# One field of an embedding tower looked up by TensorE products, 121 gathers of 31 fields in place of 126 of 32

## The chip, the cores and the metric

One core of a Trainium2 chip runs the whole program. The metric is the device time of one execution in microseconds; for the kernel before it is the median of three runs. The program is written by hand, one instruction stream per engine, with semaphores between them: PE (TensorE), DVE (VectorE), ACT (ScalarE), POOL (GpSimd) and SP (SyncE, here only an issuer of DMAs).

## What is computed

```python
e = stack([tbl_f[ids[:, f]] for f in range(32)], axis=1)   # 512 samples x 32 fields x 256, float32
z = einsum("bnd,bmd->bnm", e, e)[:, i < j]                 # 496 dots of a sample's fields
h = concatenate([z, dense_ctx], axis=1)                    # 496 + 16 features
h = maximum(h @ W_top1 + b_top1, 0)                        # 512
h = maximum(h @ W_top2 + b_top2, 0)                        # 256
y = h @ W_top3                                             # 512 x 1
```

The tables have 1000, 1250 or 12500 rows of 256 float32 (1 KB a row). On the host they are joined into one, `tables`, and the kernel adds each field's start to its ids. Table 31, the last field's, has 1000 rows.

## The kernel before

Four samples make a group: 4 x 32 rows fill the 128 partitions. There are 128 groups. For each group POOL gathers 128 rows by an indirect DMA into one of 16 buffers (`rows`, L170); it may reuse a buffer when the group that lay there is transposed (L169). PE transposes the group's 256 columns in two products with the identity (`xt_ps`, L185), VectorE or ScalarE copies two groups at a time from PSUM to `xt` (L308 the even pairs, L372 the odd ones), and PE multiplies the group with itself, two products that accumulate (`gram_ps`, L192). The dots of each sample lie on a 32x32 block of the diagonal; VectorE (samples 0 and 1) and ScalarE (2 and 3) copy them into `z` with eight small copies each per eight groups (L116). PE's order is always transpositions of a pair, then the gram products of the pair before.

When 32 groups (128 samples, a block) are done, PE computes the tower for them: the first layer of 32 products (L237), the second of 8 (L248), the last of 2 (L256), in pieces between the pairs of the next block. After the last block they come one after another, behind the last dots. PE, VectorE and ScalarE run blocks in a loop; POOL and SP have their whole stream written out.

Two groups out of 128, numbers 114 and 115, aren't gathered by POOL: SP fetches their 256 rows one at a time, with the row's number loaded into a register, 32 numbers per load (L138), and a multiplication to bytes ahead of each DMA (L144). SP also loads the weights during the first groups (L132, L134). At the start VectorE adds the table starts to the ids (L293) and makes the sums for SP (L298). A product in float32 stands in the trace as two records of PE.

## Time and profile before

| | us |
|---|---|
| median of 3 runs | 182.27 (180.78 to 182.51) |
| the profiled execution | 182.05 |
| its span | 180.2 |
| PE busy | 140.7 |
| POOL busy | 120.4 |
| DVE busy | 61.1 |
| ACT busy | 59.3 |

The profile is one execution. Busy time is the time in which an engine has an instruction at work; the span is from the first to the last instruction. The page also has slices of the span, a chain followed back from the last instruction, and groups of instructions by source line; further views are the list of waits, the timeline and the busy time in chosen stretches. All times start at the span's start. "issue" means that an engine waited for nothing that the profile shows.

### The profile page before, as it was taken

The page shows a single profiled execution, that of the slowest core. Times are in us where ns is not written, and L with a number is a line of the kernel's source. Part 1 is how long each engine was busy: PE and PEld are TensorE (multiplying, and loading weights), DVE is VectorE, ACT ScalarE, POOL GpSimd, SP SyncE. Part 2 cuts the span into 40 slices and gives each one's busy share as a digit, 9 for nine tenths or more (in the row PEclk, how much of TensorE's full clock was granted, in tenths as well). Part 3 has the DMA queues.
Part 4 walks back from the last instruction along what each step waited for, and adds up shares of the span by engine and source line. Part 5 has one row for each costly group of instructions (what it writes and reads, how often), then busy time and mean ns, then how long its engine had stood idle before and what let it go on. Part 6 is the DMA issues. An engine that isn't in the chain of part 4 may idle for free.

```text
span 180.2 us, 3918 instructions
## 1 busy us (share of the span) xinstructions
PE 140.7 (78%) x1104; PEld 125.3 (70%) x1104; DVE 61.1 (34%) x184; ACT 59.3 (33%) x185; POOL 120.4 (67%) x132
## 2 busy tenths in 40 slices
PE   0376567766789999766699999766699998885995
PEld 0155447645589999545499998555499998863993
DVE  1101615143231265352321275261411276376002
ACT  2011505232241164441331255351321345266010
POOL 4777777777777777777777777777777777750000
PEclk9999999999999999999999999999999999999699
DMA  0368973333333333343343333333334333330000
GB/s 16 95 222 250 317 238 104 110 108 102 119 106 111 108 105 117 99 113 105 102 118 96 114 103 106 117 96 115 106 101 117 95 117 103 101 114 6 0 0 0
DMA packets 8593, 19.69 MB, mean 109 GB/s; under 512 B 2594, under 2 KB 3490, under 8 KB 8580
## 3 DMA queue, kind: packets, MB, share of 16 engines
q0 software_dynamic: 6048, 16.52, 31.5%
q1 hardware_dynamic: 2388, 3.02, 5.0%
q8 instruction: 4, 0.07, 0.1%
q14 instruction: 9, 0.07, 0.1%
q10 hardware_dynamic: 144, 0.00, 0.0%
HBM read 19.54 MB, written 0.00 MB: 108 GB/s over the span
## 4 chain that ended last, share of the span: by engine, by line
PE 46%; POOL 29%; DMA 11%; issue 10%; DVE 1%; ACT 1%
POOL rows L170 29%; PE gram_ps L192 16%; PE act_ps L237 13%; DMA rows<-tables,idx 10%; PE xt_ps L185 8%; PE dve_ps L237 4%; PE act_ps L248 2%; PE dve_ps L248 2%; PE act_ps L256 1%; DMA ids_sb<-ids 1%; ACT z L116 1%; DVE z L116 1%; ACT xt L393 0%; DVE h L342 0%; DVE idx L293 0%
## 5 line engine op out<-in xcount | busy, mean ns | idle before, releaser
L170 POOL DMA_INDIRECT rows<-tables,idx x126 | 119.7, 950 | 39.9 <-issue 30.2
L185 PE MATMUL xt_ps<-ident,rows 128*128 128x128 f32 x252 | 48.3, 292 | 33.0 <-DMA rows<-tables,idx 32.9
L192 PE MATMUL gram_ps<-xt 128*128 128x128 f32 x512 | 69.6, 279 | 2.7 <-ACT xt L372 2.1
L192 PEld LDWEIGHTS gram_ps<-xt 128*128 128x128 f32 x512 | 63.0, 194 | 4.3 <-ACT xt L372 2.8
L185 PEld LDWEIGHTS xt_ps<-ident,rows 128*128 128x128 f32 x252 | 28.1, 143 | 45.1 <-DMA rows<-tables,idx 36.5
L308 DVE COPY xt<-xt_ps 128x512 f32<-128x512 f32 x32 | 22.1, 692 | 85.4 <-PE xt_ps L185 85.3
L116 ACT COPY z<-gram_ps 32x64 f32 (+5 forms) x136 | 34.8, 256 | 38.1 <-PE gram_ps L192 36.7
L116 DVE COPY z<-gram_ps 32x64 f32 (+5 forms) x136 | 34.5, 254 | 6.7 <-PE gram_ps L192 5.1
L372 ACT COPY xt<-xt_ps 128x512 f32<-128x512 f32 x31 | 18.1, 585 | 53.6 <-PE xt_ps L185 53.3
L237 PE MATMUL act_ps<-z,w_sb 128*128 (+1 forms) x192 | 23.8, 286 | 1.9 <-DVE z L116 1.9
L237 PEld LDWEIGHTS act_ps<-z,w_sb 128*128 128x128 f32 x192 | 23.1, 201 | 2.3 <-DVE z L116 2.0
L399 ACT ACTIVATE h<-act_ps,vec_sb 128x128 f32<-128x128 f32 x12 | 3.5, 366 | 22.8 <-PE act_ps L237 22.8
L237 PE MATMUL dve_ps<-z,w_sb 128*128 (+1 forms) x64 | 7.8, 275 | 0.0
L237 PEld LDWEIGHTS dve_ps<-z,w_sb 128*128 128x128 f32 x64 | 7.5, 192 | 0.0
L336 DVE TENSOR_SCALAR h<-dve_ps,vec_sb 128x128 f32<-128x128 f32 x4 | 1.4, 351 | 14.8 <-PE dve_ps L237 14.8
L248 PE MATMUL act_ps<-h,w_sb 128*128 128x128 f32 x32 | 4.3, 276 | 0.0
L248 PE MATMUL dve_ps<-h,w_sb 128*128 128x128 f32 x32 | 4.2, 275 | 0.0
L248 PEld LDWEIGHTS act_ps<-h,w_sb 128*128 128x128 f32 x32 | 3.9, 192 | 0.0
L342 DVE TENSOR_SCALAR h<-dve_ps,vec_sb 128x128 f32<-128x128 f32 x4 | 1.4, 350 | 7.4 <-PE dve_ps L248 7.4
L248 PEld LDWEIGHTS dve_ps<-h,w_sb 128*128 128x128 f32 x32 | 3.9, 192 | 0.0
L256 PE MATMUL act_ps<-h,vec_sb 128*1 128x128 f32 x16 | 2.6, 272 | 0.1
L406 ACT ACTIVATE h<-act_ps,vec_sb 128x128 f32<-128x128 f32 x4 | 1.5, 368 | 1.9 <-PE act_ps L248 1.8
(15 smaller groups left out, 6.9 us busy)
## 6 DMA issues: line engine op xcount, KB each, us to landing
sp_rows<-tables SPq DMA_DIRECT2D x256, 1.0 KB
w_sb<-w SPq DMA_DIRECT2D x8, 256.0 KB, 3.7
rows<-tables,idx POOLq DMA_INDIRECT x126, 2.8
w_sb<-w SPq DMA_DIRECT2D x1, 512.0 KB, 5.5
ids_sb<-ids SPq DMA_DIRECT2D x1, 64.5 KB, 1.9
z<-dense SPq DMA_DIRECT2D x1, 64.0 KB, 2.0
vec_sb<-vectors ACTq DMA_DIRECT2D x1, 4.0 KB, 1.8
sp_ids_sb<-sp_ids SPq DMA_DIRECT2D x1, 2.0 KB
```

The source lines that it names most:

```text
L116: last = copy(z_by_quad[FIELDS * jq:FIELDS * (jq + 1), q, bass.ds(first, count), lo:SLOTS], gram_ps[FIELDS * q:FIELDS * (q + 1), half, at: ...
L170: pool.indirect_dma_start(rows[:, g % STEP, :], None, tables, bass.IndirectOffsetOnAxis(idx[:, g:g + 1], 0)).then_inc(rows_landed[g % STEP ...
L185: last = nc.tensor.transpose(xt_ps[:, bank, place, P * k:P * (k + 1)], x[:, P * k:P * (k + 1)], ident[:])
L192: last = nc.tensor.matmul(gram_ps[:, n // HALF, n % HALF, :], x, x, start=(k == 0), stop=(k == CHUNKS - 1))
L237: last = nc.tensor.matmul(h1_ps[m], w1_sb[:, s, P * m:P * (m + 1)], z[:, s, bass.ds(col, BLOCK)], start=(s == 0), stop=(s == SLOTS - 1))
L248: last = nc.tensor.matmul(h2_ps[m], w2_sb[:, k, P * m:P * (m + 1)], h1[:, k, :], start=(k == 0), stop=(k == N1 - 1))
L256: last = nc.tensor.matmul(y_ps[:, :], w3[:, m:m + 1], h2[:, m, :], start=(m == 0), stop=(m == N2 - 1))
L308: nc.vector.tensor_copy(xt[:, 0], xt_ps[:, 0]).then_inc(xt_dve, 1)
L336: nc.vector.tensor_scalar(h1[:, m, :], h1_ps[m], b1[:, m:m + 1], 0.0, ALU.add, ALU.max).then_inc(h1_dve, 1)
L372: nc.scalar.copy(xt[:, 1], xt_ps[:, 1]).then_inc(xt_act, 1)
L399: last = nc.scalar.activation(h1[:, m, :], h1_ps[m], ACT.Relu, bias=b1[:, m:m + 1])
L406: nc.scalar.activation(h2[:, 0, :], h2_ps[0], ACT.Relu, bias=b2[:, 0:1]).then_inc(h2_act, 1)
```

## The change

Field 31 is no longer gathered. Its table is loaded whole (1000 rows as 125 partitions x 8 chunks x 256, two DMAs from ScalarE's queue). VectorE makes a mask for each chunk: entry (partition p, sample s) is 1 if sample s asks for row 8p + c (L406). PE multiplies the table's chunk with the mask, eight chunks by two halves of the columns, accumulated in two PSUM banks (L256): the result is field 31's row of all 512 samples, already transposed. It is copied to `hot_xt`, and ScalarE places four samples' columns into each group's `xt` (`place_hot`, L489).

The other 31 fields of four samples take 124 partitions. The four free partitions of each fetch take one field of the last group of the block, so 31 fetches bring 32 groups; four blocks make 124 fetches. Three of them (43, 84, 119) are fetched row by row, 352 rows by SP and 32 by ScalarE; POOL gathers the other 121. The shared columns of each fetch go to `last_xt` by a small copy (`copy_shared`, L194), the own ones to `xt` by a copy of 124 of 128 columns (`copy_own`, L187); VectorE does both for every pair, only the last fetch's copies are ScalarE's. The ring has 24 buffers in place of 16. Row numbers for the single rows are turned into bytes by one VectorE operation ahead of all (L400). The weights are loaded by ScalarE's queue. The dot copies of eight groups are spread over three pairs (3, 3 and 2 of eight). Seventeen idle transpositions of the identity stand ahead of the last block's tower. The loops of PE, VectorE and ScalarE are written out.

PE's stream begins with the look-up. Before:

```order
L174 UNCONDITIONAL_BRANCH
L185 MATMUL xt_ps<-ident,rows 128x128 x8
L192 MATMUL gram_ps<-xt 128x128 x4
L185 MATMUL xt_ps<-ident,rows 128x128 x4
L192 MATMUL gram_ps<-xt 128x128 x4
```

With the change (`act_ps` and `dve_ps` are the two banks that hold the looked-up columns):

```order
L247 UNCONDITIONAL_BRANCH
L256 MATMUL act_ps<-mask,hot_sb 128x512
L256 MATMUL dve_ps<-mask,hot_sb 128x512
...
L272 MATMUL xt_ps<-ident,rows 128x128 x8
L283 MATMUL gram_ps<-xt 128x128 x4
L272 MATMUL xt_ps<-ident,rows 128x128 x4
```

The two rows of L256 come eight times: sixteen products of 512 columns stand ahead of the first transposition.

SP's stream around its first register load, before (the last two rows alternate from there, 32 of each up to the next load):

```order
L132 DMA w_sb<-w 128x512 x8
L134 DMA w_sb<-w 128x4x256
L138 TENSOR_LOAD sp_idx
L144 ISA
L144 DMA sp_rows<-tables 1x256
```

and with the change:

```order
L217 DMA ids_sb<-ids 128x248
L218 DMA single_sb<-single_ids 1x768
L198 TENSOR_LOAD row_at
L203 DMA single_rows<-tables 1x1024 x32
L198 TENSOR_LOAD row_at
```

The register operation (ISA) ahead of each DMA is gone; the loads of weights ahead of the rows are gone too, and there are 11 register loads of 32 numbers in place of 8.

VectorE's stream at the end of the last block, before:

```order
L116 COPY z<-gram_ps 32x8x7
L116 COPY z<-gram_ps 32x8x8 x3
L308 COPY xt<-xt_ps 128x512
L116 COPY z<-gram_ps 32x4x7
L116 COPY z<-gram_ps 32x4x8 x3
L116 COPY z<-gram_ps 32x4x7
L116 COPY z<-gram_ps 32x4x8 x3
L330 COPY xt<-xt_ps 128x256
```

and with the change:

```order
L194 COPY last_xt<-xt_ps 128x8 x2
L187 COPY xt<-xt_ps 128x16x31
L180 COPY z<-gram_ps 32x8x7
L180 COPY z<-gram_ps 32x8x8 x3
L180 COPY z<-gram_ps 32x8x7
L180 COPY z<-gram_ps 32x8x8 x3
L194 COPY last_xt<-xt_ps 128x8
L187 COPY xt<-xt_ps 128x8x31
L180 COPY z<-gram_ps 32x4x7
L180 COPY z<-gram_ps 32x4x8 x3
```

The copy of the last but one fetch now stands behind eight dot copies of 32x8 elements.

```diff
-STEP = 16
+LOOKED_UP = FIELDS - 1
+HOT_CHUNKS = 8
+BLOCK_FETCHES = BLOCK_GROUPS - 1
+FETCHES = BLOCKS * BLOCK_FETCHES
+OWN = QUADS * LOOKED_UP
+PAIRS = FETCHES // 2
+RING = 24
+OCTET = 8
+SINGLE = (43, 84, 119)
+SP_ROWS = 352
+ACT_ROWS = P * len(SINGLE) - SP_ROWS
+ACT_ROW_PAIRS = range(20, 36)
+LOAD = 32
...
+IDLE_PASSES = 17
+def dots_by_pair():
+    at = {}
+    for octet in range(GROUPS // OCTET - 1):
+        first = next(pair for pair in range(PAIRS + 2) if groups_by(pair - 2) >= OCTET * (octet + 1))
+        for n, part in enumerate(((0, 3), (3, 6), (6, 8))):
+            at.setdefault(first + n, []).append((octet, part))
+    return at
+BLOCK_READY = {b: 1 + max(pair for pair, work in DOTS_AT.items()
+                          for octet, _ in work if octet == (b + 1) * BLOCK_GROUPS // OCTET - 1)
+               for b in range(BLOCKS - 1)}
...
+        def copy_own(copy, bank, places):
+            return copy(
+                xt[:, bank, places].rearrange("p l k q f -> p (l k) q f")[:, :, :, 0:LOOKED_UP],
+                xt_ps[:, bank, places, :, 0:OWN].rearrange("p l k (q f) -> p (l k) q f", q=QUADS))
+        def copy_shared(copy, bank, place, fetch):
+            b, field = divmod(fetch, BLOCK_FETCHES)
+            return copy(last_xt[:, b % 2, :, :, field], xt_ps[:, bank, place, :, OWN:P])
+        def fetch_rows(engine, kind, lo, hi):
+            _, starts = nc.values_load_multi_w_load_instructions(
+                row_at[:, lo:hi], engines=[kind], min_val=0, max_val=(tables.shape[0] - 1) * ROW_BYTES,
+                skip_runtime_bounds_check_because="each DMA checks its own address against the table's end")
+            for n, start in enumerate(starts):
+                at, p = divmod(lo + n, P)
+                yield engine.dma_start(single_u8[p:p + 1, at, :], tables_u8[bass.ds(start, ROW_BYTES)]
+                                       ).then_inc(single_landed[at], 16)
...
-            for at in range(0, SP_ROWS, SP_LOAD):
-                for n, row_id in enumerate(row_ids):
-                    group, p = divmod(at + n, P)
-                    sp.dma_start(sp_rows[p:p + 1, group, :],
-                                 tables[bass.ds(row_id, 1), :]
-                                 ).then_inc(sp_rows_landed[group], 16)
+            sp.dma_start(single_sb[:], single_ids).then_inc(single_loaded, 16)
+            sp.wait_ge(row_at_ready, 1)
+            for lo in range(0, SP_ROWS, LOAD):
+                for _ in fetch_rows(sp, mybir.EngineType.SP, lo, min(lo + LOAD, SP_ROWS)):
+                    pass
...
+            nc.gpsimd.iota(hot_number_i[:], pattern=[[1, HOT_CHUNKS]], base=0,
+                           channel_multiplier=HOT_CHUNKS).then_inc(numbered, 1)
...
-            for g in range(GROUPS):
-                if g in SP_GROUPS:
-                    continue
+            for n, fetch in enumerate(GATHERED):
+                if n == RING:
+                    pool.wait_ge(idx_ready, 2)
+                if n >= RING:
+                    pool.wait_ge(transposed, GATHERED[n - RING] + 1)
+                pool.indirect_dma_start(rows[:, n % RING, :], None, tables,
+                                        bass.IndirectOffsetOnAxis(idx[:, fetch:fetch + 1], 0)
+                                        ).then_inc(rows_landed[n % RING], 16)
...
+            def look_up():
+                for c in range(HOT_CHUNKS):
+                    if c % (HOT_CHUNKS // 2) == 0:
+                        pe.wait_ge(hot_loaded[c // (HOT_CHUNKS // 2)], 16)
+                    pe.wait_ge(mask_ready, c + 1)
+                    for k in range(CHUNKS):
+                        last = nc.tensor.matmul(hot_ps[k], hot_sb[0:hot_rows, c, P * k:P * (k + 1)],
+                                                mask[0:hot_rows, c, :],
+                                                start=(c == 0), stop=(c == HOT_CHUNKS - 1))
+                        if c == HOT_CHUNKS - 1:
+                            last.then_inc(looked_up, 1)
...
+            def gram_group(g, group_xt):
+                octet = g // OCTET
+                if g % OCTET == 0 and octet >= 2:
+                    pe.wait_ge(z_dve, octet - 1)
+                    pe.wait_ge(z_act, octet - 1)
+                for k in range(CHUNKS):
+            def gram_last(b):
+                pe.wait_ge(hot_placed_last, b + 1)
+                gram_group(BLOCK_GROUPS * (b + 1) - 1, last_xt[:, b % 2])
+            def gram_pair(pair):
+                pe.wait_ge(xt_ready, pair + 1)
+                pe.wait_ge(hot_placed, pair + 1)
+                for place in range(2):
+                    fetch = 2 * pair + place
+                    gram_group(group_of(fetch), xt[:, pair % 2, place])
+                    if (fetch + 1) % BLOCK_FETCHES == 0:
+                        gram_last(fetch // BLOCK_FETCHES)
...
-                transpose_group(s, STEP - 2, 1, 0)
-                gram_pair(s, PAIRS - 2)
-                transpose_group(s, STEP - 1, 0, 0)
-                pe.wait_ge(xt_act, PAIRS // 2 * (s + 1))
-                gram_group(STEP - 2, 1, 0)
-                pe.wait_ge(xt_dve, PAIRS // 2 * (s + 1) + 1)
-                gram_group(STEP - 1, 0, 0).then_inc(gram_done, 1)
+            look_up()
+            pe.wait_ge(ident_ready, 1)
+            transpose_pair(0)
+            for pair in range(1, PAIRS - 1):
+                transpose_pair(pair)
+                gram_pair(pair - 1)
+                mlp_at(pair)
+            gram_pair(PAIRS - 2)
+            transpose_fetch(FETCHES - 2, 1, 0)
+            pe.wait_ge(xt_ready, PAIRS)
+            pe.wait_ge(hot_placed, PAIRS)
+            gram_group(group_of(FETCHES - 2), xt[:, 1, 0])
+            transpose_fetch(FETCHES - 1, 0, 0)
+            pe.wait_ge(xt_act, 1)
+            pe.wait_ge(hot_placed, PAIRS + 1)
+            gram_group(group_of(FETCHES - 1), xt[:, 0, 0])
+            pe.wait_ge(xt_act, 2)
+            gram_last(BLOCKS - 1)
+            for _ in range(IDLE_PASSES):
+                nc.tensor.transpose(xt_ps[:, 1, 0, 0, :], ident[:], ident[:])
+            b = BLOCKS - 1
+            h1_first(b)
...
+            nc.vector.tensor_copy(hot_number[:], hot_number_i[:]).then_inc(number_ready, 1)
+            dve.wait_ge(number_ready, 1)
+            dve.wait_ge(hot_ids_loaded, 16)
+            for c in range(HOT_CHUNKS):
+                nc.vector.tensor_scalar(mask[0:hot_rows, c, :], hot_ids_sb[0:hot_rows, :],
+                                        hot_number[0:hot_rows, c:c + 1], None, ALU.is_equal).then_inc(mask_ready, 1)
+            dve.wait_ge(looked_up, CHUNKS)
+            nc.vector.tensor_copy(hot_xt[:, 1, :], hot_ps[1]).then_inc(hot_dve, 1)
+            def copy_pair(pair):
+                dve.wait_ge(transposed, 2 * pair + 2)
+                for place in range(2):
+                    copy_shared(nc.vector.tensor_copy, pair % 2, place, 2 * pair + place)
+                copy_own(nc.vector.tensor_copy, pair % 2, slice(0, 2)).then_inc(xt_ready, 1)
+            def dots_at(pair):
+                for octet, part in DOTS_AT.get(pair, ()):
+                    last = dots(OCTET * octet, OCTET, part)
+                    if part[1] == 8:
+                        last.then_inc(z_dve, 1)
...
+            for pair in range(PAIRS - 1):
+                copy_pair(pair)
+                if pair == 2:
+                    dve.wait_ge(vec_loaded, 16)
+                dots_at(pair)
+                mlp_at(pair)
+            dots_at(PAIRS - 1)
+            dots_at(PAIRS)
+            octet = GROUPS - OCTET
+            dve.wait_ge(transposed, FETCHES - 1)
+            copy_shared(nc.vector.tensor_copy, 1, 0, FETCHES - 2)
+            copy_own(nc.vector.tensor_copy, 1, slice(0, 1)).then_inc(xt_ready, 1)
+            dots(octet, OCTET // 2, (0, 8))
+            dots(octet + OCTET // 2, OCTET // 2, (0, 8)).then_inc(z_dve, 1)
...
+            act.dma_start(hot_ids_sb[0:hot_rows, :], hot_ids.to_broadcast([hot_rows, BATCH])
+                          ).then_inc(hot_ids_loaded, 16)
+            hot_by_row = hot_table.rearrange("(p c) d -> p c d", c=HOT_CHUNKS)
+            for n in range(2):
+                half = slice(n * HOT_CHUNKS // 2, (n + 1) * HOT_CHUNKS // 2)
+                act.dma_start(hot_sb[0:hot_rows, half, :], hot_by_row[:, half, :]).then_inc(hot_loaded[n], 16)
+            def place_hot(pair):
+                if pair >= 2:
+                    act.wait_ge(gram_done, groups_by(pair - 2))
+                for place in range(2):
+                    s = QUADS * group_of(2 * pair + place)
+                    last = nc.scalar.copy(xt[:, pair % 2, place, :, :, LOOKED_UP], hot_xt[:, :, s:s + QUADS])
+                last.then_inc(hot_placed, 1)
+            def place_hot_last(b):
+                if b >= 2:
+                    act.wait_ge(gram_done, BLOCK_GROUPS * (b - 1))
+                s = QUADS * (BLOCK_GROUPS * (b + 1) - 1)
+                nc.scalar.copy(last_xt[:, b % 2, :, :, LOOKED_UP], hot_xt[:, :, s:s + QUADS]
+            def load_weights(pair):
+                if pair < SLOTS:
+                    act.wait_ge(transposed, 2 * pair + 2)
+                    act.dma_start(w1_sb[:, pair, :], w1[:, pair, :]).then_inc(w1_loaded, 16)
+            act.wait_ge(hot_act, 1)
+            act.wait_ge(hot_dve, 1)
+            place_hot(0)
+            place_hot_last(0)
+            for pair in range(PAIRS - 1):
+                if pair + 1 < PAIRS - 1:
+                    place_hot(pair + 1)
+                if 2 * pair % BLOCK_FETCHES in (6, 7) and pair > BLOCK_FETCHES // 2:
+                    place_hot_last(2 * pair // BLOCK_FETCHES)
+                load_weights(pair)
+                if pair == 2:
+                    act.wait_ge(vec_loaded, 16)
+                dots_at(pair)
+                mlp_at(pair)
+                some_rows(pair)
...
+            dots(octet, OCTET // 2, (0, 4))
+            act.wait_ge(transposed, FETCHES)
+            copy_own(nc.scalar.copy, 0, slice(0, 1)).then_inc(xt_act, 1)
+            copy_shared(nc.scalar.copy, 0, 0, FETCHES - 1).then_inc(xt_act, 1)
+            dots(octet, OCTET // 2, (4, 8))
+            dots(octet + OCTET // 2, OCTET // 2, (0, 8)).then_inc(z_act, 1)
...
+    for fetch in range(FETCHES):
+        b, shared_field = divmod(fetch, BLOCK_FETCHES)
+        sample[:OWN, fetch] = QUADS * group_of(fetch) + np.arange(OWN) // LOOKED_UP
+        field[:OWN, fetch] = np.arange(OWN) % LOOKED_UP
+        sample[OWN:, fetch] = BLOCK * (b + 1) - QUADS + np.arange(QUADS)
+        field[OWN:, fetch] = shared_field
```

## Rows read from the trace of the kernel before

**Rows 1.** The page: busy us, share and instructions of each engine; POOL's slices.
```profile
PE 140.7 (78%) x1104; PEld 125.3 (70%) x1104; DVE 61.1 (34%) x184; ACT 59.3 (33%) x185; POOL 120.4 (67%) x132
POOL 4777777777777777777777777777777777750000
```

**Rows 2.** The page: the chain that ended last, by engine.
```profile
PE 46%; POOL 29%; DMA 11%; issue 10%; DVE 1%; ACT 1%
```

**Rows 3.** The list of waits: us in total, times, longest us.
```profile
PE xt_ps L185 <- DMA rows<-tables,idx: 32.9, 38, 6.4
POOL rows L170 <- issue: 30.2, 99, 0.3
POOL rows L170 <- PE xt_ps L185: 7.9, 26, 0.3
```

**Rows 4.** The timeline of POOL: start us, us, what, and the idle time before.
```profile
3.19 1.20 POOL L170 DMA_INDIRECT rows<-tables,idx  x1 [1.71 <-DVE idx L293]
4.70 0.95 POOL L170 DMA_INDIRECT rows<-tables,idx  x1 [0.30 <-issue]
...
160.08 0.95 POOL L170 DMA_INDIRECT rows<-tables,idx  x1 [0.30 <-issue]
```

**Rows 5.** DMA issues: KB each, median us from issue to landing.
```profile
w_sb<-w SPq DMA_DIRECT2D x8, 256.0 KB, 3.7
w_sb<-w SPq DMA_DIRECT2D x1, 512.0 KB, 5.5
ids_sb<-ids SPq DMA_DIRECT2D x1, 64.5 KB, 1.9
```

**Rows 6.** The timeline of VectorE at the start.
```profile
3.01 0.41 DVE L298 CUSTOM_DVE_ANT_0 sp_idx<-sp_ids_sb 1x512 uint16<-1x512 uint16 x1
```

**Rows 7.** Groups by line and form: busy us, mean ns, idle before.
```profile
L308 DVE COPY xt<-xt_ps 128x512 f32<-128x512 f32 x32 | 22.1, 692 | 85.4 <-PE xt_ps L185 85.3
L116 DVE COPY z<-gram_ps 32x64 f32 x72 | 18.9, 262 | 1.0
L330 DVE COPY xt<-xt_ps 128x256 f32<-128x256 f32 x1 | 0.4, 425 | 0.0
```

**Rows 8.** PE with work queued: a tower piece, two pairs of transpositions.
```profile
51.59 5.43 PE act_ps L237 x48
67.65 0.47 PEld L185 LDWEIGHTS xt_ps<-ident,rows 128*128 128x128 f32 x4
68.98 0.47 PEld L185 LDWEIGHTS xt_ps<-ident,rows 128*128 128x128 f32 x4
```

**Rows 9.** The timeline of PE: the first pair of gram products.
```profile
10.52 1.92 PE L192 MATMUL gram_ps<-xt 128*128 128x128 f32 x8
```

**Rows 10.** SP's single rows: the timeline; then L144 and L138, duration min/median/max.
```profile
23.61 122.20 SPq L144 DMA_DIRECT2D sp_rows<-tables  x256
...
L144 SPq FUSED_REGOPS  x256: 37/37/51, 23.5 to 145.5; - x128
L144 SPq MOVE sp_rows<-tables x256: 29/29/37, 23.6 to 145.5; - x128
L138 SPq TENSOR_LOAD <-sp_idx x8: 2072/2127/2350, 21.4 to 130.3; - x8
```

**Rows 11.** The timeline of the tail, all engines.
```profile
162.92 0.44 PE L185 MATMUL xt_ps<-ident,rows 128*128 128x128 f32 x2
163.95 1.16 PE L192 MATMUL gram_ps<-xt 128*128 128x128 f32 x8 [0.59 <-ACT xt L393]
165.14 1.75 ACT L116 COPY z<-gram_ps 32x28 f32<-32x28 f32 x8 [1.25 <-PE gram_ps L192]
173.76 1.95 PE L237 MATMUL dve_ps<-z,w_sb 128*128 128x128 f32 x16
178.40 0.28 DVE L347 COPY y_row<-act_ps 1x128 f32<-1x128 f32 x1 [0.47 <-PE act_ps L256]
```

**Rows 12.** Windows: busy us (instructions) of each engine, PE's granted clock, DMA share.
```profile
167.00:172.00 5.00, 5.00 (x33) 5.00 (x34) 0.00 (x0) 0.00 (x0) 0.00 (x0) 0.72 0.00 0
```

More of the change, by code:

```diff
@@ L287, in _ @@
+            pe.wait_ge(xt_act, 1)
[7 more added lines that the diff above has]
+            h1_first(b)
+            for m in range(1, N1):
+                h1_part(b, m)
+            h2_all(b)
+            y_all(b)
         @block.vector
```

411 lines of the change are left out of this document (199 added, 212 removed).

## The prediction

> **What bounds the kernel now.** I read the page first. PE is the busiest engine (140.7 of 180.2 us), POOL has 120.4 us but its slices stand at 7 from the second to the thirty-fifth [rows 1]. The chain of waits gives PE 46% and POOL 29% [rows 2], so the share of busy time doesn't settle it. The list of waits does: PE waits 32.9 us for landed gathers, while POOL's idle time is nearly all "issue", and its waits for PE never exceed 0.3 us, the same gap that stands ahead of every gather [rows 3]. In POOL's timeline the second gather starts at 4.70 and the 126th at 160.08 [rows 4]: 155.38 us for 124 steps, **1.253 us each**, without a break. So POOL sets the pace, and the rest is a head of 3.2 us and a tail from 160.08 to 180.25.
>
> **Fewer gathers.** 121 in place of 126, of the same 128x256 form: 5 x 1.253 = -6.27 us.
>
> **The head.** The numbers that the first gather needs come in one load of 124 KB, not 64.5 KB. 64.5 KB landed in 1.9 us and 256 KB in 3.7 [rows 5]. On that line 60 KB more cost 0.6 us, but 3.7 was measured among other transfers; the lower bound is 0, and I take +0.3. POOL's new iota lies in front of the 1.7 us that it waits for the numbers anyway; if iota took longer than about 1 us it would show one for one.
>
> **The masks.** VectorE makes eight masks of 512 elements, from SBUF to SBUF, while POOL gathers. Before, VectorE touches SBUF alone beside one gather only: the one at 3.19 took 1.20 us instead of 0.95, next to the address sum at 3.01 [rows 4, 6]. That is 0.25 us, perhaps from being first. Lower bound 0; upper bound the whole time of the masks, 8 x 0.69 by the 512-element copy from PSUM [rows 7] = 5.5 us. I take two disturbed gathers, +0.5, because that row is the only one of this kind.
>
> **The products with the masks** stand ahead of every transposition on PE: 16 of 512 columns, two records each. A 128-column record takes 5.43/48 = 0.113 us [rows 8], so 32 x 4 x 0.113 = 14.5 us at full clock; at the start gram products ran at about half speed (1.92 us for the eight records at 10.52, 1.16 at 163.95) [rows 9, 11], which adds some 2 us, and 14 more if it lasted throughout. The table (two loads of 500 KB) and the numbers (250 KB) land in series by 0.8 + 3.7 + 5.5 + 5.5 = 15.5 us at the latest [rows 5], the first half by 10. Half the products remain then: the look-up ends near 25 us. What hides it is the ring of 24 buffers: POOL first asks for one back at about 4 + 24 x 1.253 = 34 us. Up to some 33 us it costs POOL nothing; beyond, it costs one for one.
>
> **Catching up.** The first gram then runs near 27.5 us (hot copy, pair copy), not at 10.5: 17 us behind. A pair of fetches costs PE 1.33 us (transpositions at 67.65 and 68.98 [rows 8]). VectorE now copies every pair. From 692 ns at 512 elements and 425 at 256 [rows 7] a copy costs 158 ns + 1.04 ns an element: two shared ones of 8 elements 0.33, the own one of 496 elements 0.68, together 1.01 us; with its eight dot copies of 0.262 us per four pairs 1.53 us a pair. POOL needs 2.506 us for one. The first 15.5 pairs win back 15 us. A later block of 31 fetches lasts 38.8 us and holds five pairs with a piece of the tower (1.33 + 16 x 0.113 = 3.1 us) and 10.5 without: 15.7 + 16.1, 7 us won, three times. 36 us against 17: PE is with POOL again before the end, and I cost this at 0. ScalarE's small copies into xt (about 0.17 each) start when the gram two pairs back is done, beside PE's next 1.33 us: 0 as well. The weight loads move from SP to ScalarE and to 26 to 41 us; they are needed from pair 20, near 55 us: 0.
>
> **The single rows.** SP now fetches 352 rows, not 256, and a late one stops PE. The 256 took 122.20 us with 7 register loads of 2.13 us between them [rows 10]: (122.2 - 14.9)/255 = 0.421 us a row. The register operation of 37 ns ahead of each is gone. If only its own time goes, 0.384; the first of them starts at 23.5 and the first MOVE at 23.6, so a gap of its own length seems to go with it: 0.347, which I take. Start near 4.0, first load 2.1, 351 x 0.347 + 10 x 2.13 = 143.1, landing 1.9: 151.1 us. Fetch 119 is wanted behind the gather with number 117, at 4.0 + 116 x 1.253 + 2.84 = 152.2. A micro-second of room: 0. Fetch 84 (256 rows, about 111.4) comes 1.5 us after its turn, which stops PE, not POOL, and is caught up.
>
> **The tail**, from the start L of the last gather. Before [rows 11]: transposition L + 2.84, dots out at 166.89 = L + 6.81, the tower's first layer 166.99 to 175.71 = 8.72 us, y copied at 178.40. After: fetch 121 is transposed at L + 0.33 to 0.77, copied by VectorE to 1.8; then VectorE's order has eight dot copies (2.1) before fetch 122's copy (0.6), at L + 4.5; its gram 0.58, and only behind it the last transposition 0.44, L + 5.5; ScalarE's copy 0.42 by L330's row; two grams 1.16, L + 7.1; last dots 1.75, L + 8.8. That is 2.0 later than before. Against it stand the 17 idle transpositions: TensorE's granted clock was 0.72 from 167 to 172 [rows 12], that is 1.2 GHz for part of it, after a stretch with little on PE. At the loop's rate the first layer's 64 records take 7.24 us, 1.5 less. The idle ones (17 x 0.11 = 1.9 us) lie beside the last dots. The reversed last products cost 0.1. Tail: +2.0 - 1.5 + 0.1 = +0.6; without the clock +2.1, with PE early enough to spare the dot copies' delay -1.
>
> **Sum.** -6.27 + 0.3 + 0.5 + 0.6 = -4.87: a span of 175.4 us against 180.25. The profiled execution took 182.05 us, 1.8 more than its span; it lies 0.2 below the median of the three runs, 182.27. So **177.2 us**.
>
> **Rivals.**
> A, the other side: the single rows come late. With 0.384 us a row the last lands at 6.1 + 134.8 + 21.3 + 1.9 = 164.1, 12 us after its turn, and everything behind fetch 119 shifts: about 189 us. Every 10 ns a row are 3.5 us; above 0.365 us the gain is gone. For it: 1.1 us of room. Against it: the gap that goes with the operation. 10%.
> B: VectorE can't win back the 17 us. If the strided small copies cost 0.25 and the own one 0.9, a pair costs 1.92 and the gain is 9 + 3 x 2.9 = 18 us, just enough; at 2.0 it is 14, 3 us short, and the end of the gathers no longer decides: 180 to 184 us. For it: no 8-element copy is in the trace. 12%.
> C: POOL stands still while masks are made. At 0.35 us a mask, half the PSUM copy, that is 2.8 us in place of 0.5: 179.5 us. For it: the 1.20 us gather; against: the row may show only a first gather. 12%.
> The Trainium skill's page "SBUF — State Buffer", section "Who interferes with whom", says that VectorE in a two-port mode, which its scalar operations between SBUF tensors can enter, holds the port pair it shares with GpSimd for the whole instruction, and that gather descriptors can't be written meanwhile. By it the masks would cost their full length, and the sum would be that of C; no operation of that kind stands in the trace before.
> D: the change doesn't do what it says, since the step of a gather grows beside 1.25 MB of loads, the look-up lasts past 33 us, or the clock falls in spite of the idle passes: each +1 to +4 us. 6%.
>
> **Chances.** Forecast 60%, its own range 175.0 to 179.0. I call under 1% of 182.27 no change, about what a measurement of this kernel can tell. Faster (below 180.4): the forecast, C, and parts of B and D, 74%. Same: most of B, 12%. Slower (over 184.1): A and the rest, 14%. The range of 175.0 to 183.0 leaves out A, the end of B and what is better than the forecast's low end.
>
> **What would show it.** POOL: first gather near 3.5, 121 of them at 1.253, the last at about 154.6; gathers longer than 0.95 us between 5 and 10 us speak for C. PE: look-up over near 25 us, its waits turning from copies to landed rows before 80 us; if not, B. SP: the last row issued before 149 us; PE waiting for single_rows at fetch 119 by more than 1 us is A. Tail: VectorE's copy of fetch 122 about 4.5 us after the last gather's start, clock 1.0 up to the end, first layer 7.2 us. A first gather later than 4, or a POOL gap over 0.4, would make the sum wrong at its root.

## The result and the profile after

The changed kernel takes **180.29 us** (median of 16 executions, 179.45 to 181.6), the kernel before 182.34 (16 executions, 180.74 to 182.72): a ratio of **0.990**, 95% interval 0.9874 to 0.9927. The prediction had 177.2 us. The direction is right and the size is not: a gain of 1% where 2.8% was expected. The profiled execution took 179.64 us with a span of 177.8 us, against 182.05 and 180.25 before. Ratios leave out the slow executions, which lie more than 1.5% above the fastest of their kernel; medians and ranges keep them.

From the page of the changed kernel: busy time of each engine, POOL's slices and the chain by engine, as in [rows 1, 2].

```profile
PE 149.7 (84%) x1145; PEld 131.6 (74%) x1145; DVE 93.0 (52%) x351; ACT 60.1 (34%) x280; POOL 115.9 (65%) x128
POOL 1777777777777777777777777777777777720000
PE 59%; DMA 17%; POOL 12%; DVE 5%; issue 5%; ACTq 0%; ACT 0%
```

POOL's share of the chain fell from 29% to 12%, PE's rose from 46% to 59%. Where the gathers still stand on the chain and where not is told by time, not by the shares. POOL's timeline of the changed kernel (start us, us, what, idle before), to be held against [rows 4]:

```profile
5.13 1.10 POOL L243 DMA_INDIRECT rows<-tables,idx  x1 [3.56 <-DVE idx L394]
6.54 0.95 POOL L243 DMA_INDIRECT rows<-tables,idx  x1 [0.30 <-issue]
7.79 1.25 POOL L243 DMA_INDIRECT rows<-tables,idx  x1 [0.30 <-issue]
9.34 1.19 POOL L243 DMA_INDIRECT rows<-tables,idx  x1 [0.30 <-issue]
...
155.88 0.94 POOL L243 DMA_INDIRECT rows<-tables,idx  x1 [0.30 <-issue]
```

The last gather starts at 155.88, only 4.20 us earlier than before, though five gathers of 1.253 are gone. The first one starts at 5.13 and no longer at 3.19 (1.94 us), because the numbers landed late; DMA issues (KB, us to landing):

```profile
ids_sb<-ids SPq DMA_DIRECT2D x1, 124.0 KB, 3.9
```

Two gathers take 1.25 and 1.19 us in place of 0.95. VectorE's timeline has the masks beside them:

```profile
6.78 3.32 DVE L406 TENSOR_SCALAR mask<-hot_ids_sb,hot_number 125x512 f32<-125x512 int32 x8
```

The next lines show the end, from all engines' timeline. L = 155.88 is the start of the last gather.

```profile
138.73 0.44 PE L272 MATMUL xt_ps<-ident,rows 128*128 128x128 f32 x2 [0.40 <-DMA rows<-tables,idx]
143.01 1.95 PE L313 MATMUL act_ps<-z,w_sb 128*128 128x128 f32 x16
146.13 1.95 PE L313 MATMUL dve_ps<-z,w_sb 128*128 128x128 f32 x16
150.57 1.06 PE L336 MATMUL act_ps<-h,w_sb 128*128 128x128 f32 x8
155.11 0.72 PE L348 MATMUL dve_ps<-h,vec_sb 128*1 128x128 f32 x4
157.15 0.60 PE L272 MATMUL xt_ps<-ident,rows 128*128 128x128 f32 x4
157.79 0.24 DVE L194 COPY last_xt<-xt_ps 128x8 f32<-128x8 f32 x2 [0.32 <-PE xt_ps L272]
158.52 2.15 DVE L180 COPY z<-gram_ps 32x56 f32<-32x56 f32 x8
159.66 0.38 PE L272 MATMUL xt_ps<-ident,rows 128*128 128x128 f32 x2
160.79 0.41 DVE L187 COPY xt<-xt_ps 128x248 f32<-128x248 f32 x1
161.80 0.38 PE L272 MATMUL xt_ps<-ident,rows 128*128 128x128 f32 x2
163.83 1.77 DVE L180 COPY z<-gram_ps 32x28 f32<-32x28 f32 x8 [1.01 <-PE gram_ps L283]
165.71 2.02 PE L313 MATMUL act_ps<-z,w_sb 128*128 128x128 f32 x16
171.14 1.95 PE L313 MATMUL dve_ps<-z,w_sb 128*128 128x128 f32 x16
175.99 0.28 DVE L439 COPY y_row<-dve_ps 1x128 f32<-1x128 f32 x1 [0.69 <-PE dve_ps L348]
```

The third block's tower (L313, L336, L348) ends on PE at 155.8, just as the last gather starts. The pair of fetches 120 and 121 (pair 60) is transposed at 157.15 (L + 1.27) and VectorE's copy of it starts at 157.79 (L + 1.91), fetch 122 at 159.66 (its rows were there at about L - 1.25 + 2.84 = 157.5), fetch 123 at 161.80 (rows at 158.7). From L to the copy of y this kernel needs 20.11 us; before it was 178.40 - 160.08 = 18.32 [rows 11]. So 1.79 us more.

Windows of the changed kernel (busy us and instructions of PE, PEld, DVE, ACT, POOL; then PE's granted clock, DMA share, GB/s):

```profile
136.00:160.00 24.00, 23.59 (x205) 22.36 (x204) 14.01 (x54) 10.11 (x46) 15.95 (x17) 1.00 0.35 102
169.00:172.00 3.00, 3.00 (x29) 3.00 (x28) 0.35 (x1) 0.37 (x1) 0.00 (x0) 1.00 0.00 0
```

PE is busy 23.59 of the 24 us up to 160: its last wait for landed rows is 0.40 us at 138.73, for fetch 105. From there to 160 PE works without a pause, and no later gather holds it up. The clock stands at 1.00 in the tail, where it was 0.72 [rows 12].

### The profile page after: what moved, and what is told of

Read it like the earlier page. It is cut to its first block, busy times and chain, and to the rows that moved or that the text cites. A ratio compares the mean times of both kernels' runs of the same rounds, so it can differ in the third digit from the quotient of the medians.

```text
span 177.8 us, 3970 instructions
## 1 busy us (share of the span) xinstructions
PE 149.7 (84%) x1145; PEld 131.6 (74%) x1145; DVE 93.0 (52%) x351; ACT 60.1 (34%) x280; POOL 115.9 (65%) x128
## 4 chain that ended last, share of the span: by engine, by line
PE 59%; DMA 17%; POOL 12%; DVE 5%; issue 5%; ACTq 0%; ACT 0%
PE gram_ps L283 20%; DMA rows<-tables,idx 12%; POOL rows L243 12%; PE xt_ps L272 10%; PE dve_ps L313 7%; PE act_ps L313 6%; DMA hot_sb<-hot_table 5%; PE act_ps L256 5%; PE dve_ps L256 4%; PE act_ps L336 2%; PE dve_ps L336 2%; DVE z L180 2%; DVE xt L187 2%; PE dve_ps L348 1%; PE xt_ps L382 1%
## 5 line engine op out<-in xcount | busy, mean ns | idle before, releaser
L489 ACT COPY xt<-hot_xt 128x8 f32<-128x8 f32 x122 | 18.4, 202 | 78.4 <-PE gram_ps L283 77.2
L187 DVE COPY xt<-xt_ps 128x496 f32<-128x496 f32 (+1 forms) x62 | 40.9, 660 | 0.0
L194 DVE COPY last_xt<-xt_ps 128x8 f32<-128x8 f32 x123 | 15.0, 166 | 49.2 <-PE xt_ps L272 48.5
L180 DVE COPY z<-gram_ps 32x64 f32<-32x64 f32 (+3 forms) x136 | 34.2, 251 | 3.1 <-PE gram_ps L283 1.0
L180 ACT COPY z<-gram_ps 32x64 f32<-32x64 f32 (+3 forms) x136 | 34.6, 254 | 2.8 <-issue 0.3
L256 PE MATMUL act_ps<-mask,hot_sb 125*128 125x512 f32 x16 | 9.5, 676 | 10.2 <-DMA hot_sb<-hot_table 10.2
L313 PE MATMUL act_ps<-z,w_sb 128*128 128x128 f32 x128 | 15.7, 276 | 0.1
L313 PE MATMUL dve_ps<-z,w_sb 128*128 128x128 f32 x128 | 15.6, 275 | 0.0
L313 PEld LDWEIGHTS act_ps<-z,w_sb 128*128 128x128 f32 x128 | 14.9, 192 | 0.3 <-DVE z L180 0.3
L313 PEld LDWEIGHTS dve_ps<-z,w_sb 128*128 128x128 f32 x128 | 14.9, 192 | 0.0
L256 PEld LDWEIGHTS act_ps<-mask,hot_sb 125*128 125x128 f32 x16 | 3.5, 224 | 14.1 <-DMA hot_sb<-hot_table 10.2
L256 PE MATMUL dve_ps<-mask,hot_sb 125*128 125x512 f32 x16 | 9.1, 651 | 0.0
L256 PEld LDWEIGHTS dve_ps<-mask,hot_sb 125*128 125x128 f32 x16 | 3.3, 208 | 4.5 <-issue 4.5
```

The lines of the kernel that those rows point to most:

```text
L180: last = copy(z_by_quad[FIELDS * jq:FIELDS * (jq + 1), q, first:first + count, lo:SLOTS], gram_ps[FIELDS * q:FIELDS * (q + 1), o % 2, at:a ...
L187: return copy(xt[:, bank, places].rearrange("p l k q f -> p (l k) q f")[:, :, :, 0:LOOKED_UP], xt_ps[:, bank, places, :, 0:OWN].rearrange( ...
L194: return copy(last_xt[:, b % 2, :, :, field], xt_ps[:, bank, place, :, OWN:P])
L256: last = nc.tensor.matmul(hot_ps[k], hot_sb[0:hot_rows, c, P * k:P * (k + 1)], mask[0:hot_rows, c, :], start=(c == 0), stop=(c == HOT_CHUN ...
L313: last = nc.tensor.matmul(h1_ps[m], w1_sb[:, s, P * m:P * (m + 1)], z[:, s, BLOCK * b:BLOCK * (b + 1)], start=(s == 0), stop=(s == SLOTS - 1))
L489: last = nc.scalar.copy(xt[:, pair % 2, place, :, :, LOOKED_UP], hot_xt[:, :, s:s + QUADS])
```

## The experiments

The theory after the result: (1) the first numbers land late because ScalarE's queue issues 1.25 MB at the same moment, 1.9 us; (2) near the end PE works off the third tower and not the landed rows, which together with VectorE's order costs the tail 1.2 us more than predicted. The rivals: the wait for the numbers is the size of the load; the tail is VectorE's work, whatever its order; the masks or the idle products play a larger part. Ratios are against the kernel before, timed beside the variant. Verdicts between two variants come from their medians. The variants were timed in three sets, in which the kernel before had medians of 182.06, 182.12 and 182.01 us, and 182.34 beside the changed kernel; so a difference of 0.3 us between sets says nothing. L is the start of each run's own last gather.

**Numbers first.** ScalarE waits for the numbers before it issues the loads of the look-up.

```diff
+            act.wait_ge(ids_loaded, 16)
             act.dma_start(hot_ids_sb[0:hot_rows, :], hot_ids.to_broadcast([hot_rows, BATCH])
```

> ScalarE's queue waits for the gathers' numbers before it starts the table's loads. Theory 1 (the 1.25 MB beside it delay the 124 KB): the numbers are there near 3.0 us instead of 4.66, the first gather starts near 3.4 instead of 5.13, the look-up ends about 2.3 us later and is hidden, and the span falls by 1.6 to 1.8 us, from 177.8 to about 176.1. Rival (the load is slow because it is twice as large): the first gather stays near 5.1, the span at 177.8. Rival (PE's arrears, not POOL, decide the end): first gather early, span unchanged.

178.57 us (178.22 to 179.59), ratio 0.9834 [0.9789, 0.9878]: 1.7 below the changed kernel by the medians, 1.4 by the spans of the profiled executions (176.4 and 177.8). The numbers in the DMA issues, then POOL's timeline, then VectorE's:

```profile
ids_sb<-ids SPq DMA_DIRECT2D x1, 124.0 KB, 2.1
```

```profile
3.38 1.32 POOL L243 DMA_INDIRECT rows<-tables,idx  x1 [1.80 <-DVE idx L394]
...
8.75 1.25 POOL L243 DMA_INDIRECT rows<-tables,idx  x1 [0.30 <-issue]
10.30 1.19 POOL L243 DMA_INDIRECT rows<-tables,idx  x1 [0.30 <-issue]
```

```profile
7.69 3.37 DVE L406 TENSOR_SCALAR mask<-hot_ids_sb,hot_number 125x512 f32<-125x512 int32 x8 [3.51 <-DMA hot_ids_sb<-hot_ids]
```

The same 124 KB land in 2.1 us in place of 3.9. Of the 1.94 us of the head the size makes 0.19 (first gather at 3.38, for 3.19 with 64.5 KB); the other 1.75 go with the loads issued beside it. The two long gathers moved with the masks (from 6.78 to 7.69), so they belong to them.

**The same three loads in the kernel before.** Into tensors that nothing reads; ScalarE waits for them later.

```diff
+            act.dma_start(spare_ids[0:125, :], hot_ids.to_broadcast([125, BATCH])).then_inc(spare_loaded, 16)
+            hot_by_row = hot_table.rearrange("(p c) d -> p c d", c=8)
+            for n in range(2):
+                act.dma_start(spare_sb[0:125, 4 * n:4 * n + 4, :], hot_by_row[:, 4 * n:4 * n + 4, :]
+                              ).then_inc(spare_loaded, 16)
```

> The kernel before with the change's three first loads of ScalarE's queue (250 KB and twice 500 KB, into tensors that nothing reads) and nothing else of it. Theory 1 (these loads delay the gathers' numbers, whatever their size): the 64.5 KB land near 4 us instead of 2.73, the first gather starts 1 to 1.8 us later, and the span grows by as much, to 181.3 to 182. Rival (only the doubled load suffers): first gather at 3.2 and span 180.2.

183.52 us (181.88 to 185.12), ratio 1.0093 [1.0051, 1.0135], 1.5 above the kernel before. The numbers in the DMA issues, then POOL's timeline:

```profile
ids_sb<-ids SPq DMA_DIRECT2D x1, 64.5 KB, 3.8
```

```profile
5.03 1.10 POOL L173 DMA_INDIRECT rows<-tables,idx  x1 [3.55 <-DVE idx L296]
```

The very load of [rows 5] that took 1.9 us takes 3.8 with those three beside it, and the first gather starts at 5.03 in place of 3.19. Theory 1 holds from both sides; which of the three loads delays the numbers, neither run tells.

**The order at the end.** Fetch 122 is transposed ahead of the gram of pair 60, and VectorE copies it before its dots.

```diff
-            gram_pair(PAIRS - 2)
             transpose_fetch(FETCHES - 2, 1, 0)
+            gram_pair(PAIRS - 2)
...
-            dots_at(PAIRS - 1)
-            dots_at(PAIRS)
             octet = GROUPS - OCTET
...
             copy_own(nc.vector.tensor_copy, 1, slice(0, 1)).then_inc(xt_ready, 1)
+            dots_at(PAIRS - 2)
+            dots_at(PAIRS - 1)
+            dots_at(PAIRS)
```

> VectorE copies fetch 122 ahead of the eight dot copies of groups 112 to 119, and PE transposes fetch 122 ahead of the gram products of fetches 120 and 121. Theory 2 (these eight copies delay the last transposition): fetch 122's copy comes near 3 us after the last gather's start instead of 4.83, the last transposition near 4 instead of 5.8, the last dots are out 0.4 to 1.2 us earlier, span 176.6 to 177.4. Rival (VectorE's total work in the tail decides, 24 dot copies and two fetch copies in any order): last transposition earlier, last dots unchanged within 0.3 us, span 177.8.

179.64 us (178.2 to 180.08), ratio 0.987 [0.9822, 0.9918]: 0.65 below the changed kernel by the medians, with intervals that overlap. VectorE's timeline (L is 156.19 here):

```profile
158.91 0.25 DVE L194 COPY last_xt<-xt_ps 128x8 f32<-128x8 f32 x2 [0.32 <-PE xt_ps L272]
160.02 0.17 DVE L194 COPY last_xt<-xt_ps 128x8 f32<-128x8 f32 x1 [0.29 <-PE xt_ps L272]
160.43 5.64 DVE L180 COPY z<-gram_ps 32x56 f32<-32x56 f32 x24
```

Fetch 122 is copied 1.0 us earlier after L (3.8, not 4.8), but 24 dot copies now run without a gap to 166.07 = L + 9.88, against L + 9.73 in the changed kernel. Counted from L the order gives nothing, as the rival said. But this execution and the one of the changed kernel differ ahead of the edit: the pair of fetches 120 and 121 is copied at L + 2.72 here and at L + 1.91 there. From that copy to the last dots it is 7.16 us here and 7.81 there. So the order is worth some 0.65 us once the pair comes at the same time. That is what theory 2 expected; by the medians it isn't clear of the noise.

What makes the pair late is on PE. Its last wait for rows, in its timeline, then the transfer it waits for, from the chain (start us, us, what), the changed kernel's second:

```profile
139.85 0.44 PE L272 MATMUL xt_ps<-ident,rows 128*128 128x128 f32 x2 [1.25 <-DMA rows<-tables,idx]
134.91 4.89 DMA rows<-tables,idx
134.62 4.06 DMA rows<-tables,idx
```

The rows of fetch 105 landed 4.89 us after their gather's start, in the changed kernel 4.06, where the median is 2.8. PE waits 1.25 us for them here, 0.40 in the changed kernel, 0.57 with the numbers first, 1.06 without idle products and 0.62 with the masks made twice. In all five traces PE then needs 18.42 or 18.43 us, without a wait, to the transposition of fetches 120 and 121. So a late landing there goes to the end whole. Without the wait that transposition would come at L + 0.81 to 0.87 in each. The rows of fetch 121, the second of the pair, are due at L - 2.50 + 2.84 = L + 0.34, so the tower alone makes PE late. Why these rows land late, no run shows.

**Dots and towers earlier.** The dots of eight groups start one pair sooner and take two pairs in place of three, so the tower of a block starts two pairs sooner.

```diff
-        first = next(pair for pair in range(PAIRS + 2) if groups_by(pair - 2) >= OCTET * (octet + 1))
-        for n, part in enumerate(((0, 3), (3, 6), (6, 8))):
+        first = next(pair for pair in range(PAIRS + 2) if groups_by(pair - 1) >= OCTET * (octet + 1))
+        for n, part in enumerate(((0, 4), (4, 8))):
```

> The dot copies of eight groups are made in two pairs (4 and 4) behind the last pair's gram products, not in three (3, 3, 2) one pair later; with them each block's tower starts two pairs earlier, without a wait for dots. Nothing else is changed; the head stays late. Theory 6 (the tail is long because the third block's tower keeps PE working without a pause from fetch 102 on, and eight dot copies stand ahead of fetch 122's): the last transposition at 4.4 us or less after the last gather's start instead of 5.8, the last dots out at about 7.7 instead of 9.7, span 175.8 to 176.3 instead of 177.8. Rival (VectorE's and ScalarE's dots, in whatever order, or PE's total work decide): dots out at 9.2 or later, span within 0.5 us of 177.8.

178.16 us (177.89 to 178.35), ratio 0.9797 [0.976, 0.9833]: 2.1 below the changed kernel. All engines' timeline of the end (L is 156.00):

```profile
156.33 0.44 PE L272 MATMUL xt_ps<-ident,rows 128*128 128x128 f32 x2 [0.73 <-DMA rows<-tables,idx]
156.80 0.24 DVE L194 COPY last_xt<-xt_ps 128x8 f32<-128x8 f32 x2 [0.49 <-PE xt_ps L272]
159.18 0.41 DVE L187 COPY xt<-xt_ps 128x248 f32<-128x248 f32 x1
160.18 0.38 PE L272 MATMUL xt_ps<-ident,rows 128*128 128x128 f32 x2
162.22 1.81 DVE L180 COPY z<-gram_ps 32x28 f32<-32x28 f32 x8 [1.01 <-PE gram_ps L283]
```

PE waits for landed rows again at 156.33, and the last dots are out at L + 8.03, 1.7 earlier than in the changed kernel. That is the same last gather with a shorter tail. The edit moves the tower and also takes four of the eight dot copies out of the way of fetch 122. The lines tell the two apart: the pair of fetches 120 and 121 is copied at L + 0.80, not L + 1.91, which is PE's part, 1.1 us; from that copy to the last dots it is 7.23 us, not 7.81, which is the part of the dot copies, 0.6.

**The tower alone one pair earlier**, the dots where they were (`1 +` taken out of `BLOCK_READY`).

```diff
-BLOCK_READY = {b: 1 + max(pair for pair, work in DOTS_AT.items()
+BLOCK_READY = {b: max(pair for pair, work in DOTS_AT.items()
```

> Each tower piece of blocks 0 to 2 stands one pair earlier on PE, VectorE and ScalarE. Theory 4 (PE reaches the end in arrears because the third block's tower lies in pairs 51 to 58 of 62): one pair more to catch up, the last transposition comes up to 1 us sooner and the span falls by 0.3 to 0.8 us. Rival (the first piece then waits for dots that VectorE has not copied, about 0.5 to 1 us each time, and the end is VectorE's): span unchanged or up to 0.5 us more.

181.51 us (179.73 to 182.13), ratio 0.9977 [0.994, 1.0013]: 1.2 above. The list of waits (us in total, times, longest) has a new one; in the changed kernel PE stood idle for 0.1 us in all ahead of these products:

```profile
PE act_ps L313 <- DVE z L180: 3.3, 3, 1.1
```

Three towers start before their dots are copied and stop PE. Moved without its dots, the tower gains nothing.

**No idle products** (`IDLE_PASSES = 0`).

> The 17 idle transpositions are left out. Theory 3 (they keep the clock): the granted clock falls below 1 in the first layer of the last block, whose 64 records take 8.7 us instead of 7.4, and the span grows by 1.3 to 1.5 us. Rival (PE is busy enough in this tail without them): clock 1.0, span unchanged.

180.88 us (179.19 to 182.85), ratio 0.991 [0.9873, 0.9946]. The median is 0.6 above the changed kernel, but the executions spread so widely that this decides nothing. Four of the twelve lie at 182.08 to 182.85, above all sixteen of the changed kernel (at most 181.6). One of the four is the profiled one (182.32), which shows what can happen (PE's timeline, then a window):

```profile
166.73 2.48 PE L313 MATMUL act_ps<-z,w_sb 128*128 128x128 f32 x16 [1.91 <-DVE z L180]
169.00 3.17 PE L313 MATMUL dve_ps<-z,w_sb 128*128 128x128 f32 x16
```

```profile
169.00:172.00 3.00, 3.00 (x17) 3.00 (x17) 0.00 (x0) 0.37 (x1) 0.00 (x0) 0.58 0.00 0
```

After 1.91 us in which PE waited for the dots the clock stands at 0.58, and sixteen records take 3.17 us, not 1.95; the first layer lasts 9.0 us, not 7.4.

**The idle products in the kernel before**, the only edit.

```diff
             step(STEPS - 1, last=True)
+            for _ in range(17):
+                nc.tensor.transpose(xt_ps[:, 1, 1, 0:P], ident[:], ident[:])
```

> The kernel before, with the 17 idle transpositions ahead of the last block's tower and nothing else of the change. Theory 3 (they keep the clock at 2.4 GHz): clock 1.0 to the end, the 64 records of the first layer in 7.3 us instead of 8.72, span 178.8 instead of 180.2. Rival (in this tail PE is idle in other places too, so the clock falls all the same): unchanged, or later by up to 0.3 us.

180.52 us (180.38 to 180.68, 10 executions), ratio 0.9948 [0.9914, 0.9983]. PE's timeline:

```profile
164.68 2.02 PE L285 MATMUL xt_ps<-ident 128*128 128x128 f32 x17
166.79 5.60 PE L237 MATMUL act_ps<-z,w_sb 128*128 128x128 f32 x48
```

48 records take 5.60 us and not 6.93. Of the 23 executions of the kernel before that were timed beside it, seven with a mean granted clock of 1.00 took 180.4 to 180.7 us, thirteen with 0.97 to 0.99 took 181.9 to 182.4, and three with 0.98 took 183.3 to 183.6. With the idle products all ten lie in the first group. They are worth 1.6 us in an execution in which the clock would fall, and nothing in one in which it would not.

**The masks made twice**, the second time into a tensor that nothing reads.

```diff
+            for c in range(HOT_CHUNKS):
+                nc.vector.tensor_scalar(spare[0:hot_rows, c, :], hot_ids_sb[0:hot_rows, :],
+                                        hot_number[0:hot_rows, c:c + 1], None, ALU.is_equal)
```

> VectorE makes the eight masks a second time, into a tensor that nothing reads, right behind the first. Theory 5 (a gather that overlaps mask operations takes about 0.3 us longer, because VectorE's operations between SBUF tensors hold POOL up): two or three more gathers of 1.2 us instead of 0.95, all later gathers 0.5 to 0.7 us later, span up by as much. Rival (the longer gathers come from the loads beside them or from being among the first): the added masks lie beside gathers of 0.95 us, span unchanged.

181.65 us (180.51 to 182.3), ratio 0.9983 [0.9949, 1.0016]: 1.4 above. The timeline of POOL, then VectorE's with the second set of masks:

```profile
7.85 1.25 POOL L244 DMA_INDIRECT rows<-tables,idx  x1 [0.30 <-issue]
9.41 1.28 POOL L244 DMA_INDIRECT rows<-tables,idx  x1 [0.30 <-issue]
10.99 2.46 POOL L244 DMA_INDIRECT rows<-tables,idx  x1 [0.30 <-issue]
```

```profile
10.09 3.25 DVE L410 TENSOR_SCALAR spare<-hot_ids_sb,hot_number 125x512 f32<-125x512 int32 x8
```

A gather that takes 0.95 us undisturbed ends at 13.45, right when the last mask does (13.34). The three take 2.1 us more than undisturbed ones, against 0.54 in the changed kernel, and the last gather starts 1.7 later. Expected were 0.5 to 0.7: the effect grows faster than the number of masks.

**The three edits together**: numbers first, dots and towers early, fetch 122's transposition ahead of pair 60's gram.

> The gathers' numbers loaded first, the dot copies and towers two pairs earlier, and fetch 122 transposed ahead of the gram products of fetches 120 and 121. If the head and the tail are two separate causes their gains add: 1.7 and 2 us, span near 174, first gather at 3.4, last dots 7.4 us after the last gather's start. If something else bounds the end (PE's total work, which starts when the look-up does), the span stays above 175.

176.06 us (176.01 to 176.34), ratio 0.9685 [0.9649, 0.9721]: 4.2 below the changed kernel, more than the 1.7 and 2.1 of the single ones. By the spans it is 3.6 us (174.2 for 177.8), against 1.4 and 1.5. Last gather at 154.34, last dots out at L + 7.63, 0.4 earlier than with the early dots alone: fetch 122, transposed ahead of the gram, is copied at L + 2.71 in place of L + 3.09.

**Masks from PSUM.** On top of that, one product with a row of ones spreads the 512 numbers over the partitions into PSUM, and the masks read them there. The numbers come as one row of 2 KB, no longer as the load of 250 KB.

```diff
+                nc.tensor.matmul(spread[0:hot_rows, :], ones[0:1, 0:hot_rows], hot_ids_f[:],
+                                 start=True, stop=True).then_inc(ids_spread, 1)
...
-                nc.vector.tensor_scalar(mask[0:hot_rows, c, :], hot_ids_sb[0:hot_rows, :],
+                nc.vector.tensor_scalar(mask[0:hot_rows, c, :], spread[0:hot_rows, :],
```

> On top of the kernel of e8: field 31's ids are loaded once as one row, cast, spread over the partitions by one product with ones, and the masks are compared from PSUM instead of SBUF. Theory 5 (only an operation between SBUF tensors holds POOL up): every gather takes 0.95 us apart from the first, the last one starts 0.5 us earlier, span 0.5 us less than e8's 174.2. Masks take 0.69 us each instead of 0.41, PE's look-up ends some 2 us later, hidden. Rival (VectorE's writes to SBUF suffice to hold POOL up): two gathers of about 1.2 us remain or become more, span as in e8.

175.51 us (175.36 to 175.65), ratio 0.9669 [0.9625, 0.9713], 0.55 below the three edits alone, and the executions of the two don't overlap. The last gather starts 0.44 us earlier (153.90). VectorE's timeline, then POOL's:

```profile
7.20 5.36 DVE L414 TENSOR_SCALAR mask<-gram_ps,hot_number 125x512 f32<-125x512 f32 x8 [2.16 <-PE gram_ps L256]
```

```profile
7.62 0.95 POOL L248 DMA_INDIRECT rows<-tables,idx  x1 [0.30 <-issue]
8.87 0.95 POOL L248 DMA_INDIRECT rows<-tables,idx  x1 [0.30 <-issue]
```

The masks take longer (5.36 us, not 3.4), and no gather beside them does: every one from 5.12 to 12.62 takes 0.94 or 0.95. The load of 250 KB, which is gone too, isn't the cause: with the numbers first it had landed by 7.69, and both long gathers came after that.

**The first numbers in a load of their own** (25 KB for 25 fetches), on top of the three edits.

> On top of the kernel of e8: the numbers of the first 25 fetches come as a load of their own (25 KB) ahead of the other 124 KB. If size is what is left of the head, the first gather starts near 3.1 us instead of 3.4 and the span falls by 0.2 to 0.3 us. Rival (a load's fixed time decides): unchanged within 0.1 us.

175.85 us (175.35 to 176.5), ratio 0.9684 [0.9639, 0.9729]. The first gather starts at 2.93, but the gathers from 8.14 on take 1.06, 1.28 and 1.19, and the last starts at 154.39. A gain of 0.2 by the medians can't be told from none here.

**All of it**: the three edits, the masks from PSUM and the first load.

> e8 with both the masks from PSUM and the first ids alone. If both gains are real they add: span 0.7 to 0.8 us below e8's 174.2, near 173.4, time near 175.3.

**175.13 us** (175.03 to 175.18), ratio 0.965 [0.9607, 0.9694]: 6.9 us below the kernel before and 5.2 below the changed one. First gather at 3.12, last at 153.35. That is 0.4 below the kernel with the three edits and the masks from PSUM (175.36 to 175.65, last gather at 153.90), without overlap: here the first load gains.

## Why the prediction missed the size

**The head failed: 0.3 predicted, 1.94 measured.** The step drew a line from 64.5 KB in 1.9 us to 256 KB in 3.7 and put the 124 KB on it. It noted that the 3.7 was measured among other transfers and never asked what the 1.9 was measured beside: two loads of 2 and 4 KB. The change issues 1.25 MB on ScalarE's queue at the same moment, and the two experiments on it show that this alone brings the first gather 1.75 and 1.84 us late, the second at 64.5 KB. The term for the size was near (0.19 for 0.3); what it left out, at nothing and without a reason, was the change's own loads beside it. The prediction's sign of being wrong, a first gather later than 4, was there (5.13). The Trainium skill's page "DMA: Bandwidth & Descriptors", section "Issuing engines are not separate DMA queues", says that transfers started by different engines run on the same 16 DMA engines and interleave; these rows agree (1.9 against 3.8 us). Missed here: 1.6 us.

**The tail failed: 0.6 predicted, 1.79 measured.** The step "PE is with POOL again before the end, and I cost this at 0" is the one at fault. The balance by blocks was right on average: from 60 to 150 us PE waits for landed rows 15 times. But it was struck over whole blocks and not at the end. The third tower lies in the pairs 51 to 58 of 62 and takes PE 3.12 us a pair (its pieces start at 143.01 and 146.13), where POOL takes 2.50; PE then has three pairs to win it back. The traces give its size: fetch 121 is transposed at about 157.37 (the third of four records from 157.15), 1.15 us after 156.22, where its rows were due. Of this 0.75 are the tower's work and 0.40 is the late landing of fetch 105 just ahead of it, which PE no longer wins back. VectorE's copies of the pair are a little shorter than taken, so its dots begin 0.8 to 0.9 behind the prediction's place and all that follows keeps that: fetch 122 is copied by L + 5.3, not 4.5, and the last dots end at L + 9.73, not L + 8.8. The first layer (7.38, not 7.24) and the rest up to the copy of y (0.2 more than before, for 0.1) make up the 1.2. That VectorE's eight dot copies hold up fetch 122 was right, and so was their size (2.15 for 2.1). The early dots took 1.7 us off this tail, 1.1 through PE and 0.6 through those dot copies.

**What held.** 121 gathers at 1.250 us for 1.253 (0.3 us in favour of the change). The masks: 0.54 us in two gathers for 0.5. The look-up: last pair of products at 25.18 for "near 25", its first two pairs at half speed. This end was right by another route, though: the prediction had PE wait for the table's second half until 15.5 us, and PE waited only for the first, until 10.20, and never again. First gram at 27.71 for 27.5. A pair's copies on VectorE 0.24 + 0.66 us, below the 1.01 taken, so rival B had nothing to stand on. The single rows: SP's timeline has

```profile
8.84 138.16 SPq L203 DMA_DIRECT2D single_rows<-tables  x352
```

which is, less ten register loads of 2.13 us [rows 10], (138.16 - 21.3)/351 = 0.333 us a row for 0.347; the last is issued at 146.8, and PE doesn't wait for fetch 119. Rival A fell. The clock in the tail was 1.00 (behind a wait of 2.19 us for rows it was 0.73 from 50 to 54 us and 0.69 from 54 to 56, but PE waited for rows again up to 59.89, so this cost nothing at the end), and the idle products were worth the 1.5 us taken (1.6 in the kernel before), if the clock would have fallen.

**Rival C was right in mechanism and wrong in price.** Gathers are held by masks made from SBUF to SBUF: 2.46 us for one gather beside twice the masks, 0.95 for all beside masks from PSUM. The rule of the Trainium skill's page "SBUF — State Buffer", section "Who interferes with whom", agrees with both rows: VectorE in a two-port mode, which a `tensor_scalar` between SBUF tensors can enter, holds the port pair it shares with GpSimd. But eight masks cost 0.54 us and not 2.8. So the full length of the masks, which the prediction drew from the rule, did not come. Perhaps the gathers get in between single masks; no run shows it.

**The sum.** The last gather was forecast for 154.6 and came at 155.88, +1.3 (head +1.6, pitch -0.3). The tail was 1.2 longer. That makes the 2.4 us between the forecast span of 175.4 and 177.8. The other 0.65 of the 3.1 us missed is the distance of the median, 180.29, from the profiled execution, 179.64. The traces offer a reason for it: the wait for fetch 105 differs by 0.85 us between them, is shortest in the changed kernel's own trace, and goes to the end whole. With the early dots PE waits for rows once more behind the tower (0.73 us at 156.33), which would absorb such a delay, and the executions spread over 0.5 us, not 2.1. That this holds for the executions without a trace is not shown. So 180.29 lies outside the forecast's own 175.0 to 179.0, and inside 175.0 to 183.0 by luck: that range was drawn to take in rivals B and C, and what came was neither.

## What to carry to other kernels

Price a transfer on the path by what is in flight beside it after the change; that a new load goes out on another engine's queue is no protection, and a wait that lets the critical one land first can be free. When periodic extra work is hidden by slack won between its turns, strike the balance at the last turn, not over a period, because what isn't won back by then is in the tail. And look into the order behind the last arrival: four dot copies taken out of it gave 0.6 us, and the same work in another order 0.4 to 0.65. To see such amounts, compare two traces from the last event that the edit leaves alone, since the executions differ ahead of it.

## What the runs showed of the hardware that was not expected

- A load of 64.5 KB on SP's queue lands in 1.9 us beside two loads of 2 and 4 KB, and in 3.8 beside 1.25 MB issued on ScalarE's; one of 124 KB in 2.1 to 2.2 and 3.9 to 4.3.
- Eight masks of 512 elements, 32-bit integers to floats from SBUF to SBUF (0.42 us each), cost the gathers 0.54 us; sixteen in a row cost 2.1, most of it in one gather of 2.46. With PSUM as the source (0.67 each) it is none.
- Most executions of the kernel before are of two kinds 1.6 us apart, one with a mean granted clock of 1.00, the other with 0.97 to 0.99; the one that was traced is of the second, with 0.72 in the tail. Seventeen transpositions of no use, placed where PE waits for the last dots, leave only the faster kind.
- In the changed kernel's trace a gather's rows land 2.8 us after its start in the median, but up to 6.7. One that lands 4.1 to 4.9 us after its start, just ahead of a stretch in which PE has no pause, delays the end by as much as PE waits for it.
